# Routed feed-forward layers: the gather of rows moved ahead of a wait, and four tiles ahead

### What is the reference?

```python
route = jax.nn.sigmoid(x @ Wr + br)
max_prob = jnp.max(route, axis=1, keepdims=True)
max_ind = jnp.argmax(route, axis=1)
out = jnp.zeros_like(x)
for e in range(n_experts):
    mask = (max_ind == e)[:, None].astype(x.dtype)
    y = jax.nn.gelu(x @ W1[e], approximate=False) @ W2[e]
    out = out + mask * y
out = out * max_prob
```

### What does the change do?

The gather in the loop is for tile s + 4 in place of s + 3, and is issued in front of the wait for the last addition. It waits for `tail_in` instead: VectorE has then taken the tile's weights out of the place for rows that is to be written again. Ids have eight places, numbered by `w`, so that a gather's ids never go into a place that an addition in flight may read. Four gathers go out ahead of the loop in place of three. The tables of columns and ids get one more entry. The number `w` runs from 0 to 7 over four pairs; rows, results and weights use `w % RING`. The copy of an expert's first matrix is unchanged.

```diff
--- before.py
+++ after.py
@@ -1851,14 +1851,14 @@
         chosen = sb("chosen", [P, NT + 1, EXPERTS], BF16)
         tiles_of, start, ends = sb("tiles_of", [P, EXPERTS]), sb("start", [P, EXPERTS]), sb("ends", [P, EXPERTS])
         tile_at, lane_at = sb("tile_at", [P, G, NT], F16), sb("lane_at", [P, G, NT], F16)
-        ids = sb("ids", [P, COLS + 3], I32)
+        ids = sb("ids", [P, COLS + 4], I32)
         ends_of, room_of = sb("ends_of", [P, 1]), sb("room_of", [P, 1])
         lf = sb("lf", [1, 1])
-        expert, column, last_pair_sb = sb("expert", [1, S + 2], I32), sb("column", [1, S + 3], I32), sb("last_pair", [1, 1], I32)
+        expert, column, last_pair_sb = sb("expert", [1, S + 2], I32), sb("column", [1, S + 4], I32), sb("last_pair", [1, 1], I32)
 
         rows, rowsT = sb("rows", [P, RING, ROW]), sb("rowsT", [P, 2, KD, P])
         hT, y = sb("hT", [P, 2, FB, P]), sb("y", [P, RING, D])
-        weight, row_ids, bias = sb("weight", [P, RING]), sb("row_ids", [P, RING], I32), sb("bias", [P, 2, FB])
+        weight, row_ids, bias = sb("weight", [P, RING]), sb("row_ids", [P, 2 * RING], I32), sb("bias", [P, 2, FB])
         opened, warm = sb("opened", [P, 1]), sb("warm", [P, 1])
 
         early = rows[:].rearrange("p v d -> p (v d)")
@@ -1894,6 +1894,7 @@
         parts_done, lanes_done, table_mm, ids_done = sem("parts"), sem("lanes"), sem("table_mm"), sem("ids")
         ids_in, ids_seen, tail_in, y_free, y_taken, acc_in = (
             sem("ids_in"), sem("ids_seen"), sem("tail"), sem("y_free"), sem("y_taken"), sem("acc_in"))
+        row_free = sem("row_free")
         rT_mm, rT_sb, h_mm, hT_sb, y_mm, y_sb, w1_in = (
             sem(n) for n in ("rT_mm", "rT_sb", "h_mm", "hT_sb", "y_mm", "y_sb", "w1_in"))
         y_out = core.lasting_semaphore(f"{name}_y_out")
@@ -1912,7 +1913,7 @@
             with eng.Fori(0, S // 2 // PAIRS) as g:
                 with eng.If(g * PAIRS <= last_pair):
                     for q in range(PAIRS):
-                        step(g * PAIRS + q, q % 2)
+                        step(g * PAIRS + q, q)
                     if finish is not None:
                         with eng.If(last_pair < g * PAIRS + PAIRS):
                             finish()
@@ -1921,10 +1922,10 @@
 
             last_pair = eng.value_load(last_pair_sb[:], min_val=0, max_val=S // 2 - 1)
 
-            def pair(i, h):
+            def pair(i, q):
                 with eng.If(i <= last_pair):
                     for u in range(2):
-                        step(i * 2 + u, u, 2 * h + u, i, last_pair)
+                        step(i * 2 + u, u, 2 * q + u, i, last_pair)
 
             each_pair(eng, last_pair, pair)
             return last_pair
@@ -1975,38 +1976,40 @@
             pool.wait_ge(pairs_done, 3)
             pool.tensor_copy(last_pair_sb[:], lf[:]).then_inc(pairs_done, 1)
 
-            def gather(s, v):
+            def gather(s, w):
 
                 if local:
                     at = pool.value_load(column[0:1, bass.ds(s, 1)], min_val=0, max_val=COLS + 1)
                 else:
                     at = s
-                pool.tensor_copy(row_ids[:, v:v + 1], ids[:, bass.ds(at, 1)]).then_inc(ids_in, 1)
+                pool.tensor_copy(row_ids[:, w:w + 1], ids[:, bass.ds(at, 1)]).then_inc(ids_in, 1)
                 pool.wait_ge(ids_in, s + 1)
                 pool.sem_inc(ids_seen, 1)
-                pool.indirect_dma_start(rows[:, v, :], None, table, bass.IndirectOffsetOnAxis(ap=row_ids[:, v:v + 1], axis=0),
-                                        bounds_check=TOK, oob_is_err=False).then_inc(rows_in[v], 16)
-
-            def add_rows(s, u, v, i, last_pair):
-
+                pool.indirect_dma_start(rows[:, w % RING, :], None, table, bass.IndirectOffsetOnAxis(ap=row_ids[:, w:w + 1], axis=0),
+                                        bounds_check=TOK, oob_is_err=False).then_inc(rows_in[w % RING], 16)
+
+            def add_rows(s, u, w, i, last_pair):
+
+                with pool.If(i + 1 < last_pair):
+                    pool.wait_ge(tail_in, s + 3)
+                    pool.sem_inc(row_free, 1)
+                    gather(s + RING, (w + RING) % (2 * RING))
                 pool.wait_ge(y_out, s * 16 + 16)
                 pool.sem_inc(y_free, 1)
-                with pool.If(i + u < last_pair):
-                    gather(s + 3, (v + 3) % RING)
                 pool.wait_ge(y_sb, s + 3)
                 pool.sem_inc(y_taken, 1)
-                pool.indirect_dma_start(stream, bass.IndirectOffsetOnAxis(ap=row_ids[:, v:v + 1], axis=0), y[:, v, :], None,
+                pool.indirect_dma_start(stream, bass.IndirectOffsetOnAxis(ap=row_ids[:, w:w + 1], axis=0), y[:, w % RING, :], None,
                                         bounds_check=TOK - 1, oob_is_err=False, compute_op=ALU.add).then_inc(y_out, 16)
 
             pool.wait_ge(pairs_done, 4)
             last_pair = pool.value_load(last_pair_sb[:], min_val=0, max_val=S // 2 - 1)
             if local:
                 pool.wait_ge(where_done, 1)
-                starts = [pool.value_load(column[0:1, s:s + 1], min_val=0, max_val=COLS + 1) for s in range(3)]
+                starts = [pool.value_load(column[0:1, s:s + 1], min_val=0, max_val=COLS + 1) for s in range(RING)]
             pool.wait_ge(stored, STORED)
             pool.wait_ge(ids_done, 1)
-            for s in range(3):
-                with (pool.If(last_pair > 0) if s == 2 else nullcontext()):
+            for s in range(RING):
+                with (pool.If(last_pair > 0) if s >= 2 else nullcontext()):
                     at = starts[s] if local else s
                     pool.tensor_copy(row_ids[:, s:s + 1], ids[:, bass.ds(at, 1)]).then_inc(ids_in, 1)
                     if local:
@@ -2258,7 +2261,8 @@
                     ins = dve.tensor_scalar(bias[:, u, :], b1_sb[:, bass.ds(e, 1), :].rearrange("p e f -> p (e f)"), 0.0, None, ALU.add)
                 ins.then_inc(w1_in, 1)
 
-            def step(s, u, v, i, last_pair):
+            def step(s, u, w, i, last_pair):
+                v = w % RING
                 e = dve.value_load(expert[0:1, bass.ds(s, 1)], min_val=0, max_val=EXPERTS - 1)
                 dve.wait_ge(rT_mm, s + 3)
                 if affine:
@@ -2330,7 +2334,8 @@
                 act.wait_ge(tail_in, s + 3)
                 act.activation(y[:, v, :], ps[:, Y_BANK[u], 0:D], ACT.Copy, scale=weight[:, v:v + 1]).then_inc(y_sb, 1)
 
-            def tile(s, u, v, i, last_pair):
+            def tile(s, u, w, i, last_pair):
+                v = w % RING
                 activations(s, u)
                 with (nullcontext() if u else act.If(i > 0)):
                     weigh(s - 1, 1 - u, (v - 1) % RING)
```

### Where does the old version spend its time?

How to read it: one execution, slowest core, us unless ns; L and a number is a source line. 1 busy time by engine, 2 the same in 40 slices (tenths; PEclk the granted TensorE clock), 3 DMA queues, 4 the chain that set the end, 5 groups by cost and what they waited for, 6 DMA issues and landing times. The chain is left out here.

```text
span 2173.4 us, 39673 instructions
## 1 busy us (share of the span) xinstructions
PE 2013.2 (93%) x12648; PEld 1474.7 (68%) x12652; DVE 1038.0 (48%) x2419; ACT 933.5 (43%) x1932; POOL 728.1 (33%) x814
## 2 busy tenths in 40 slices
PE   6899999888999999879999888999999998898998
PEld 5566656642322232469999777999999998566897
DVE  6885853667877785442322164222222221685221
ACT  1422652257777778413333241333333333363232
POOL 0123973410000000314444341334334333684243
PEclk9999999999999999989999988999999999899999
DMA  5003300053111112271222266222222212506211
GB/s 167 20 1 129 125 5 1 1 168 53 40 50 43 38 40 96 76 248 34 34 33 35 44 227 201 38 35 35 35 33 36 37 32 30 184 21 218 67 33 25
DMA packets 125501, 150.45 MB, mean 69 GB/s; under 512 B 28278, under 2 KB 105943, under 8 KB 125389
## 3 DMA queue, kind: packets, MB, share of 16 engines
q1 hardware_dynamic: 94477, 116.41, 16.8%
q0 software_dynamic: 24288, 31.81, 9.0%
q10 hardware_dynamic: 6624, 0.79, 0.3%
HBM read 113.33 MB, written 37.38 MB: 69 GB/s over the span
## 5 line engine op out<-in xcount | busy, mean ns | idle before, releaser
L2083 PE MATMUL banks<-m_rowsT,x_normT 128*128 128x128 f32 x4032 | 476.1, 277 | 4.9 <-DVE m_rowsT L2270 2.4
L2083 PEld LDWEIGHTS banks<-m_rowsT,x_normT 128*128 128x128 f32 x4032 | 465.5, 193 | 21.6 <-issue 4.6
L2092 PE MATMUL banks<-m_experts,m_hT 128*128 x2016 | 456.8, 380 | 0.0
L2092 PEld LDWEIGHTS banks<-m_experts,m_hT 128*128 128x128 f32 x2016 | 373.2, 190 | 47.2 <-issue 0.2
L2321 ACT ACTIVATE m_hT<-banks,m_bias 128x128 f32<-128x128 f32 x848 | 242.4, 369 | 258.9 <-PE banks L2083 258.9
L2789 ACT ACTIVATE sh_pT<-banks 128x1024 f32<-128x1024 f32 x256 | 250.8, 1023 | 26.5 <-PE banks L2746 26.4
L2270 DVE COPY m_rowsT<-banks 128x256 f32<-128x256 f32 x88 | 37.4, 425 | 435.9 <-PE banks L2074 435.9
L2331 ACT ACTIVATE m_y<-banks,m_weight 128x256 f32<-128x256 f32 x126 | 59.8, 474 | 355.6 <-PE banks L2095 291.6
L2813 DVE TENSOR_REDUCE sh_mhalf<-banks 128x1 f32<-128x512 f32 x308 | 194.3, 684 | 35.6 <-PE banks L2694 35.4
L1998 POOL DMA_INDIRECT scratch_acc<-m_y,m_row_ids x106 | 169.3, 1597 | 122.0 <-issue 61.9
L2255 DVE TENSOR_SCALAR x_normT<-m_experts 128x2048 f32 x129 | 158.3, 1227 | 75.2 <-issue 71.0
(11 more groups left out here) (411 smaller groups left out, 2757.5 us busy)
## 6 DMA issues: line engine op xcount, KB each, us to landing
m_experts<-L_W SPq DMA_DIRECT2D x32, 1024.0 KB, 10.7
m_experts<-L1f_W SPq DMA_DIRECT2D x16, 1024.0 KB, 9.4
a_bt<-bias SPq DMA_DIRECT2D x16, 616.0 KB, 3.8
scratch_parts<-sp_part SPq DMA_DIRECT2D x48, 128.0 KB, 1.9
scratch_rows<-x_norm SPq DMA_DIRECT2D x12, 512.0 KB, 3.4
sh_ks<-scratch_parts SPq DMA_DIRECT2D x93, 64.0 KB, 2.2
sh_qs<-scratch_parts SPq DMA_DIRECT2D x90, 64.0 KB, 2.3
scratch_acc<-x_resid SPq DMA_DIRECT2D x8, 512.0 KB, 2.9
```

The source lines that it names most:

```text
L2083: mm = pe.matmul(ps[:, H_BANK[u] + f // 4, f % 4 * P:(f % 4 + 1) * P], w1_tile[:, u, k, f * P:(f + 1) * P], rowsT[:, u, k, :], start=(k == ...
L2092: mm = pe.matmul(ps[:, Y_BANK[u], 0:D], hT[:, u, f, :], experts.w2[:, bass.ds(slot_of(e), 1), f, :], start=(f == 0), stop=(f == FB - 1 and ...
```

### What were the times without the change?

| what | value |
|---|---|
| time, median of 3 runs | 2172.44 us (2170.95 to 2173.98) |
| time of the profiled execution | 2175.15 us |
| its span | 2173.4 us |
| PE (TensorE) busy | 2013.2 us, 93% |
| DVE (VectorE) busy | 1038.0 us, 48% |
| ACT (ScalarE) busy | 933.5 us, 43% |
| POOL (GpSimd) busy | 728.1 us, 33% |
| first products L2083, PE | 476.1 us in 4032 matmuls |
| second products L2092, PE | 456.8 us in 2016 matmuls |
| additions L1998, POOL | 106 + 20 issues, mean 1597 ns for the first 106 |
| gathers L1987, POOL | 117 issues, mean 1066 ns |
| copies of ids L1984, POOL | 117, mean 356 ns; 328.9 us idle before them |

### Did it help?

Run time stayed within half a per cent, down by 0.29%.

The changed kernel took 2170.36 us in the median of 19 runs (2160.4 to 2179.18), the kernel before 2172.11 us in 19 (2168.8 to 2180.8). The ratio of after to before is 0.9971, with a 95% interval of 0.9957 to 0.9985. That is 6.3 us of the 2172.44 us, worked out from the ratio; the means of the runs lie 4.7 us apart (2168.8 and 2173.5), the medians 1.8 us. Single executions of one kernel lie up to 19 us apart, so most of what follows rests on the traces.

What follows compares the result with a forecast made beforehand. TensorE was taken to set the pace in the three routed stages, rarely held by the gather chain. The sum was 2172.4 less 2 to 3, plus 0 to 1: 2170.5 us, range 2166 to 2175.5 us.

Steps and rivals of the forecast that it cites:

- the size of TensorE's wait: Routed loops: idle time before the row transposes ending with a loop gather, 3.1 us in 9 records over 126 tiles.
- the chain of addition, gather, transposes: Routed stages: the addition's landing, 5.14 us where slow, leaves this chain, which rarely holds TensorE.
- perhaps 2 us: Row transposes: the real part of the 3.1 us, since the records count weight loads and matmuls, which overlap.
- The steady stretch: Routed stages: first products at 2101.16 and 2108.40 us, 7.24 us apart, TensorE setting the pace and GpSimd keeping the rhythm.
- The fourth gather ahead of each loop: Ahead of three loops: about 1.06 us of GpSimd plus its copy, counted as 0 to 1 us, TensorE being in its first tile.
- The way to the slower side: Loops: gather and addition in flight slow one another and the weights' copy, about 0.1 us a tile, 2185 us; slower chance 0.11.
- some tenths sooner: In the loop: the earlier gather lets the addition go out some tenths of a microsecond sooner, which nothing waits for.
- The last addition of a stage: Ends of the routed stages: the last additions carry no gather and stay as they are.
- 2 to 3 us: Whole kernel: the saving taken from 2172.4 us, before 0 to 1 us is added.
- within 0.2%: Whole kernel: time changed by no more than 0.2%, chance 0.75; faster by more 0.14, slower by more 0.11.

### Why was the prediction right in kind and wrong in size?

**The main cause.** The kernel became faster because TensorE no longer loses time to row gathers that landed just in time. Before, the rows of a tile landed a median of 0.60 to 0.85 us ahead of their transposes; 24 of the tile periods of the three routed loops were longer than the regular 7.36 us (7.24 in the last stage), by 5.4 us together. After, the rows land 11 us ahead and not one period is long. The three loops together went from 898.1 to 892.0 us, the ratio of the times is 0.9971 (0.9957 to 0.9985), 6.3 us. Two kernels that each made half of the change confirm it. With the gather in front of the wait but only three tiles ahead, the lead was 3.8 us and the loops took 892.0 us, ratio 0.9970. With four tiles ahead but behind the wait as before, the lead was 7 us and the loops 893.0 us with no long period, though its ratio, 0.9984 (0.9967 to 1.0001), doesn't settle it by itself; at equal granted clock its executions were 6.1 us faster (4.7 to 7.5).

**The step that failed: the size of TensorE's wait.** The prediction named the right mechanism: the gather leaves the chain of addition, gather, transposes. It then took the idle time that the trace puts down to a loop gather, 3.1 us in 9 records, and cut it to "perhaps 2 us". The direct waits were indeed 2.1 us in six periods. But another 3.3 us was lost in 18 periods at whose end the rows had landed in time. Half of it, at seven turns of the loop, stood in the page under another name: 4.6 us of "issue" in the idle time before the weight loads of the first product, L2083, 0.9 us of it left after. That row was on the page and wasn't used. The other half had no row: 0.04 to 0.25 us in each of eleven periods that began with a tile whose rows had landed 0.04 to 0.24 us ahead. The dependence on the lead shows it belongs to the gathers: at the ends of TensorE's loop trips in the second stage the next period was 0, 0, 0.06, 0.13, 0.17, 0.44 and 0.62 us too long at leads of 0.73, 0.71, 0.60, 0.58, 0.51, 0.37 and 0.04 us, and nothing was lost at any lead of 1.9 us or more in the five kernels that had them. The records of TensorE's sequencer show how. It can't pass the wait for the rows before they land, and at those turns of the loop it then needed 4.2 to 4.4 us to reach the next first product, while the array had 3.68 us of work left from the start of the transposes. With a lead of 11 us it was there after 3.0 us. The Trainium skill, "TensorE: Matmul & The Clock Gate", section "Architectural detail: the array is 16× 32×32, not 1× 128×128", gives TensorE a queue of 64 instructions, which would let it run ahead of the array like that; no run here shows the depth.

**The steady stretch was read at a good moment.** The prediction quoted one period of 7.24 us in which GpSimd "keeps the same rhythm" and concluded that the chain rarely holds TensorE. That holds for most tiles: only 24 periods of the loops were long. What was not worked out was the time from landing to need, 0.7 us in that stretch, less than the variation of a gather (2.8 to 6.5 us from issue to landing) or one late instruction of GpSimd (an addition that started 0.92 us late made two periods 0.37 and 0.62 us too long).

**The time between issue and landing.** A gather landed 2.9 us after its issue in the median, an addition after 3.8 us. The Trainium skill, "DMA: Bandwidth & Descriptors", section "Anatomy of one DMA — SWDGE (gpsimd) path", names about 2.0 us of fixed time for a DMA from GpSimd, most of it the receipt of the last write, plus the bytes at 436 GB/s. For the 135 KB of a gather that is an estimate of 2.3 us. The trace has 2.9 us, and that is the one that counts. How much of it is fixed no run here shows, since all gathers had one size.

**Added work: no cost shows.** The fourth gather ahead of each loop was put at 0 to 1 us. The span outside the loops, 1275.3 us before and 1274.9 us after, can't show so little, since it differs by 13 us between runs. From the first gather of a stage to the first transposes it is 6.0, 7.7 and 6.5 us before and 6.1, 8.5 and 6.3 us after. The 0.8 us of the second stage isn't the fourth gather's: the kernel with four tiles ahead behind the wait issues it too and has 7.7 us. It stands in 28 matmuls ahead of the transposes, which took 9.06 us in place of 8.30; why is not shown. In the loop, gather and addition in flight together did not slow one another: they land 2.9 and 3.8 us after issue in the median in both kernels. The way to the slower side, 0.1 us a tile, didn't occur.

**The additions were said to go out some tenths sooner: they did not.** They start 0.88 us after ScalarE's result in the median before and after, and within 0.92 us in 116 of 126 tiles before and 121 after, so GpSimd had been there in time already. It made no difference. The last addition of a stage, which was said to stay as it was, is the exception: it follows the one before it 0.3 to 0.4 us sooner, 1.0 us in the three stages.

**The sum.** 2172.4 less 2 to 3 us became 2170.5 us, and most of the chance (0.75) went to "within 0.2%". By the ratio the time is 2166.1 us, a gain of 0.29% with an interval of 0.15 to 0.43%. The median of the runs, 2170.36 us, lies inside the range of 2166 to 2175.5; the gain doesn't agree with it being called no change. With the 5.4 us of long periods in place of 2 to 3 the sum would have been 2167 us.

### What carries over to other kernels?

When a stream of DMAs feeds an engine that seems never to wait, measure the lead, the time from landing to need, tile by tile: a lead of 0.6 us beside landings of 2.9 to 3.8 us is a kernel at the edge, whatever its busy share says. Count what it costs by the distance of equal instructions in neighbouring rounds, not by the idle time put down to the DMA; here the direct waits held under half, and the rest stood under "issue" or in no row at all. A gather that stands behind a wait it doesn't need can be freed by more places for its indices: in front of the same wait, at the old depth of three tiles, it gave the whole gain.

### What did the runs show of the hardware?

- Some fills by GpSimd in front of an indirect DMA are nearly free: between the copy of the ids and the gather 0.86 us pass in any case, one fill of 0.15 us moved the gather by 0.03 us, and two of 0.23 us each by 0.06 us.
- TensorE lost up to 0.6 us at the turn of its loop when a wait shortly before it was satisfied late: in the longest stage its sequencer needed 4.2 to 4.4 us from there to the next first product, the array only 3.68 us. The profile then names no releaser.
- The changed kernel ran from 2160.4 to 2179.18 us. The fastest executions show a mean granted clock of 0.977 to 0.978, the slowest 0.967; in the profiled ones the spread lay outside the routed loops.
